# First attention of a four-layer kernel: split queries copied four batches at a time, shift rows by DMA, key groups prepared two slots later, a new order at the front

### What is the reference?

```python
q = (x @ Wq.T + bq).reshape(Bx, Nx, H, D)
k = (encoder_output @ Wk.T + bk).reshape(Bx, -1, H, D)
v = (encoder_output @ Wv.T + bv).reshape(Bx, -1, H, D)
scale = 1.0 / jnp.sqrt(jnp.asarray(D, x.dtype))
att = jnp.einsum('bnhd,bthd->bhnt', q, k) * scale
att = jax.nn.softmax(att, axis=-1)
y = jnp.einsum('bhnt,bthd->bnhd', att, v).reshape(Bx, Nx, C)
y = y @ Wp.T + bp
...
top_idx = jax.lax.top_k(pT, cap)   # the feed-forward block routes over the tokens of all batches
```

### What does the change do?

It does six things in the first attention. (1) `qrep` and `qparts` are laid out for four batches, and six transfers carry two pairs at once (the front still sends the first pair alone). (2) The shift rows of batches 1 to 31 go from `shiftT` to `qrep` by one DMA a batch, issued by SP, in place of the VectorE copy; TensorE's `shift_turn(b + 1)` now stands ahead of `maxima_scores(b + 2)`, and ScalarE's copy ahead of the slot's first exponential. (3) The keys of group g are computed and split from slot 6g-8 instead of 6g-10; the last two operations of the split come a slot later, and their transfers stand at fixed slots. (4) The front prepares four pairs instead of three. (5) SP's program is ordered by slot, and the loads of later stages move in it. (6) Some zero fills change engine or place, and the second part of the output biases loads later. The arithmetic is the same.

```diff
@@ -86,24 +86,26 @@
 VSLOTS = 3
-SPARE = (("k", 0), ("v", 0), ("k", 1), ("v", 1), ("k", 2), ("v", 2), ("k", 3), ("v", 3), ("v", 4), ("k", 4), ("v", 5), ("k", 5), ("v", 6), ("v", 7))
-KEYS_AT = {max(0, 6 * g - 10): g for g in range(1, KGROUPS)}
+SPARE = (("k", 0), ("v", 0), ("k", 1), ("v", 1), ("k", 2), ("v", 2), ("v", 3), ("k", 3), ("v", 4), ("k", 4), ("v", 5), ("v", 6), ("k", 5), ("v", 7))
+KEYS_IN = {1: (1, 0), 2: (1, 1), 6: (2, 0), 7: (2, 1), 13: (3, 0), 14: (3, 1), 18: (4, 0), 19: (4, 1), 25: (5, 0), 26: (5, 1)}
+KEYS_AT = {max(0, 6 * g - 8): g for g in range(1, KGROUPS)}
 VALUES_AT = {4 * v - 3: v for v in range(1, NB // VGROUP)}
 VROWS = 32
-QRING = 4
-LEAD = 3
+QUADS = NB // 4
+QRING = 2
+LEAD = 4
 XL = D + NE
-X_PARTS = ((0, 2), (2, 8), (8, 16), (16, 24), (24, 32))
+X_PARTS = ((0, 2), (2, 10), (10, 16), (16, 24), (24, 32))
 X_GROUP = (0, 1, 2, 3, 3)
...
 L0X_SHAPES = (
-    (BF16, NPAIR, 2, KRING, NT), (F32, VSLOTS * VGROUP, D), (BF16, QRING, NPAIR, 2 * P), (F32, 2, NH, P), (F32, 2, NH, VROWS),
+    (BF16, NPAIR, 2, KRING, NT), (F32, VSLOTS * VGROUP, D), (BF16, QRING, NPAIR, 4 * P), (F32, 2, NH, P), (F32, 2, NH, VROWS),
     (F32, KGROUP * NT), (F32, KGROUP * NT), (BF16, NPART, KGROUP * NT), (F32, 2 * P), (F32, 2 * P),
-    (BF16, 2, NPART, 2 * P), (F32, 2 * P), (F32, D), (F32, P), (BF16, P), (BF16, SROWS), (F32, 2, D), (F32, 2, P),
+    (BF16, 2, NPART, 4 * P), (F32, 2 * P), (F32, D), (F32, P), (BF16, P), (BF16, SROWS), (F32, 2, D), (F32, 2, P),
     (F32, 2, D), (F32, D), (F32, NE))
...
@@ -323,8 +326,9 @@
                          lg_ps=1, lg=1, q0=1, qrest=1, q1=1, q2=1, xb=1)
-        q_in = [book.stage(-(-(STEPS_ALL - r) // QRING), **{f"q_in{r}": 16 * len(TERMS)}) for r in range(QRING)]
-        l0x = book.stage(NB, s_ps=3, smax=3, shift0=1, shift1=1, shiftT_ps=1, shiftT=1, shift=1, st_ps=4, p=4, vb=1,
+        q_in = [book.stage(QUADS // QRING, **{f"q_in{r}": 16 * len(TERMS)}) for r in range(QRING)]
+        shift_in = [book.stage(NB // 2 - 1 + r, **{f"shift_in{r}": 16}) for r in range(2)]
+        l0x = book.stage(NB, s_ps=3, smax=3, shift0=1, shift1=1, shiftT_ps=1, shiftT=1, st_ps=4, p=4, vb=1,
                          av_ps=1, pt_act=1, pt_ps=1, rden=1, o=1, oT_ps=1, oT=1, y_ps=1, xup=1)
@@ -488,10 +492,21 @@
             e.tensor_tensor(rest, whole, part(0), ALU.subtract).then_inc(l0k["krest"], 1)
+
+        def end_of_keys(e, g):
+
+            b0, b1 = key_group(g)
+            n = (b1 - b0) * NT
+            rest = krest[:, 0:n]
+            part = lambda k: kparts[:, k, 0:n]
             l0k.wait(e, "krest", 0, g + 1)
...
             e.tensor_tensor(part(2), rest, part(1), ALU.subtract).then_inc(l0k["k2"], 1)
+
+        def query_part(s, part):
+
+            return qparts[:, s // 2 % 2, part, s % 2 * 2 * P:(s % 2 + 1) * 2 * P]
...
@@ -756,18 +772,26 @@
                 if g < KSLOTS:
-                    e.wait_ge(s_vinit, g + 1)
+                    e.wait_ge((s_vinit, s_const)[g], (1, 6)[g])
                 else:
...
-            def queries_in(s):
-
-                if s >= QRING:
-                    l0x.wait(e, "st_ps", 2 * (s - QRING) + 1, 4)
+            def queries_in(n, first, last, done):
+
+                if n >= QRING:
+                    l0x.wait(e, "st_ps", 4 * (n - QRING) + 3, 4)
+                cols = slice(2 * P * first, 2 * P * (last + 1))
                 for t, (part, _) in enumerate(TERMS):
-                    l0q.wait(e, f"q{part}", s, 1)
-                    e.dma_start(qrep[t:TROWS:len(TERMS), s % QRING, :, :], qparts[:, s % 2, part, :]).then_inc(q_in[s % QRING][f"q_in{s % QRING}"], 16)
+                    l0q.wait(e, f"q{part}", 2 * n + last, 1)
+                    e.dma_start(qrep[t:TROWS:len(TERMS), n % QRING, :, cols], qparts[:, n % 2, part, cols]).then_inc(done, 16)
+
+            def shift_to_queries(b):
+
+                cols = slice(b % 4 * P, b % 4 * P + P)
+                l0x.wait(e, "shiftT", b, 1)
+                e.dma_start(qrep[TROWS:P, (b // 4) % QRING, :, cols], over(shiftT[TROWS:P, :], 1, NPAIR))\
+                    .then_inc(shift_in[b % 2][f"shift_in{b % 2}"], 16)
@@ -778,37 +802,37 @@
             load("l0x", *LOADS["l0x"])
+            load("ctx", *LOADS["ctx"])
             shift_rows(0)
-            load("ctx", *LOADS["ctx"])
             keys_in(0, 0)
-            queries_in(0)
-            load("gb", *LOADS["gb"])
-            queries_in(1)
-            shift_rows(1)
+            queries_in(0, 0, 0, s_first_q)
             part_of_x(2)
-            queries_in(2)
-            load("ctx2", *LOADS["ctx2"])
-            for s in range(LEAD, STEPS_ALL + LEAD):
-                b = 2 * (s - LEAD)
-                if s == LEAD + 1:
-                    keys_in(1, 1)
-                for half in range(2):
-                    if (b - 2 * half) % KGROUP == 0 and KSLOTS <= (b - 2 * half) // KGROUP + 1 < KGROUPS:
-                        keys_in((b - 2 * half) // KGROUP + 1, half)
-                if is_pair(s):
-                    queries_in(s)
-                if s == LEAD:
-                    keys_in(1, 0)
-                if s in (LEAD, LEAD + 1):
-                    part_of_x(s - LEAD + 3)
-                if s == LEAD + 2:
+            load("gb", LOADS["gb"][0])
+            queries_in(0, 1, 1, q_in[0]["q_in0"])
+            queries_in(1, 0, 1, q_in[1]["q_in1"])
+            for b in range(NB):
+                if is_batch(b + 1):
+                    shift_to_queries(b + 1)
+                if b % 4 == 0 and 2 <= b // 4 + 1 < QUADS:
+                    n = b // 4 + 1
+                    queries_in(n, 0, 1, q_in[n % QRING][f"q_in{n % QRING}"])
+                if b in KEYS_IN:
+                    keys_in(*KEYS_IN[b])
+                if b == 0:
+                    shift_rows(1)
+                    load("ctx2", *LOADS["ctx2"])
+                if b in (3, 5):
+                    part_of_x(3 + b // 5)
+                if b == 9:
+                    load("gb", *LOADS["gb"][1:])
+                if b == 10:
                     load("sel", *LOADS["sel"])
-                if s == LEAD + 3:
+                if b == 11:
                     load("cg", *LOADS["cg"])
-                if s == LEAD + 4:
+                if b == 15:
                     load("kg", *LOADS["kg"])
-                if LEAD + 5 <= s < LEAD + 13:
-                    load("l0f", LOADS["l0f"][s - LEAD - 5])
+                if b in (9, 11, 15, 17, 21, 22, 23, 27):
+                    load("l0f", LOADS["l0f"][(9, 11, 15, 17, 21, 22, 23, 27).index(b)])
@@ -913,13 +937,16 @@
                 plus(q32, front_psum(), b03[:, 0:1], l0q, "qT")
-                if s >= 2:
-                    q_in[(s - 2) % QRING].wait(e, f"q_in{(s - 2) % QRING}", (s - 2) // QRING, 16 * len(TERMS))
-                plus(qparts[:, s % 2, 0, :], front_psum(), b03[:, 0:1], l0q, "q0")
+                if s >= 4 and s % 2 == 0:
+                    q_in[s // 2 % QRING].wait(e, f"q_in{s // 2 % QRING}", (s // 2 - 2) // QRING, 16 * len(TERMS))
+                plus(query_part(s, 0), front_psum(), b03[:, 0:1], l0q, "q0")
...
                 l0x.wait(e, "shiftT_ps", b, 1)
-                l0x.wait(e, "shift", b - 1, 1)
+                if b == 1:
+                    e.wait_ge(s_first, 5)
+                elif b > 1:
+                    shift_in[(b - 1) % 2].wait(e, f"shift_in{(b - 1) % 2}", (b - 2) // 2, 16)
                 copy(shiftT[TROWS:P, :], ps[TROWS:P, 3, 0:P], l0x, "shiftT")
@@ -951,9 +978,9 @@
             tokens(0)
+            queries(0)
             e.wait_ge(s_vinit, 1)
             half_keys_in(e, 0, 1)
-            queries(0)
             e.wait_ge(s_w["l0z"], 16 * len(LOADS["l0z"]))
@@ -961,12 +988,14 @@
             shift_turned(0)
+            tokens(3)
+            queries(3)
             def slot(b, s, u):
+                if is_batch(b + 1):
+                    shift_turned(b + 1)
                 if is_batch(b):
                     exponential(b, 0)
-                if is_batch(b + 1):
-                    shift_turned(b + 1)
                 if is_batch(b):
@@ -1365,13 +1394,15 @@
             def query_cols(b):
-                return (b // 2) % QRING, slice(b % 2 * P, b % 2 * P + P)
+                return (b // 4) % QRING, slice(b % 4 * P, b % 4 * P + P)
...
                 ring, cols = query_cols(b)
-                if b % 2 == 0:
-                    q_in[ring].wait(e, f"q_in{ring}", b // 2 // QRING, 16 * len(TERMS))
+                if b == 0:
+                    e.wait_ge(s_first_q, 16 * len(TERMS))
+                elif b % 4 == 0 or b == 2:
+                    q_in[ring].wait(e, f"q_in{ring}", b // 4 // QRING, 16 * len(TERMS))
                 g = b // KGROUP
@@ -1390,7 +1421,10 @@
                 if k == 0:
-                    l0x.wait(e, "shift", b, 1)
+                    if b:
+                        shift_in[b % 2].wait(e, f"shift_in{b % 2}", (b - 1) // 2, 16)
+                    else:
+                        e.wait_ge(s_first, 5)
```

(50 more changed lines are left out.)

### What did one profiled run look like?

How to read it: one execution, slowest core, us unless ns; L and a number is a source line. 1 busy time by engine, 2 the same in 40 slices (tenths; PEclk the granted TensorE clock), 3 DMA queues, 4 the chain that set the end, 5 groups by cost and what they waited for, 6 DMA issues and landing times.

```text
span 670.7 us, 12663 instructions; the slowest of 8 cores (655.0 to 670.7 us)
## 1 busy us (share of the span) xinstructions
PE 584.8 (87%) x4545; PEld 468.0 (70%) x4545; DVE 374.2 (56%) x1163; ACT 280.2 (42%) x656; POOL 207.7 (31%) x343
## 2 busy tenths in 40 slices
PE   3895968989895787899899977999999999789998
PEld 2564756767673576785799965676777777479897
DVE  5574847778884864349622243655555464683311
ACT  2272646757774343356511231323223112455443
POOL 6546635655632110001910022446001124340000
PEclk9895987979998795979955887999998799699999
DMA  7642522232310162371000034000000000000000
GB/s 159 152 134 74 124 76 75 78 88 76 87 37 15 54 204 64 103 229 32 1 1 0 1 131 120 1 1 0 1 1 1 8 4 0 1 1 0 1 10 8
DMA packets 44007, 36.17 MB, mean 54 GB/s; under 512 B 7805, under 2 KB 38213, under 8 KB 43818
## 3 DMA queue, kind: packets, MB, share of 16 engines
q1 hardware_dynamic: 42938, 34.81, 18.9%
q10 hardware_dynamic: 1008, 0.56, 0.3%
HBM read 24.85 MB, written 0.26 MB: 37 GB/s over the span
## 4 chain that ended last, share of the span: by engine, by line
PE 51%; DVE 7%; ACT 3%; DMA 3%; issue 2%; POOL 1%; DVEq 0%; ACTq 0%; POOLq 0%
PE ps L1258 48%; PE ps L1262 3%; DMA arena<-bfly_dn_dram 2%; DMA arena<-bfly_up_dram 1%; DVE xl L2494 1%; ACT arena L880 1%; DVE arena L2333 1%; DVE arena L2441 1%; ACT arena L851 0%; ACT arena L1045 0%; DVE st L2324 0%; POOL arena L2976 0%; DVE nmx L2128 0%; DVE smx L2123 0%; POOL rstd L2924 0%
## 5 line engine op out<-in xcount | busy, mean ns | idle before, releaser
L1258 PE MATMUL ps<-arena 77*32 77x128 f32 (+12 forms) x3568 | 437.4, 304 | 30.3 <-issue 6.2
L1258 PEld LDWEIGHTS ps<-arena 128*128 128x128 f32 (+7 forms) x3568 | 348.0, 161 | 95.6 <-issue 40.0
L851 ACT ACTIVATE arena<-ps 128x256 f32<-128x256 f32 (+5 forms) x185 | 63.7, 367 | 71.8 <-PE ps L1262 35.7
L929 ACT ACTIVATE arena<-ps 77x512 f32<-77x512 f32 x128 | 75.2, 592 | 43.8 <-PE ps L1258 42.3
L1262 PE MATMUL ps<-eye,arena 128*128 128x128 f32 (+1 forms) x298 | 59.6, 307 | 24.9 <-issue 7.4
L1262 PEld LDWEIGHTS ps<-eye,arena 128*128 128x128 f32 (+1 forms) x298 | 38.0, 155 | 47.0 <-issue 30.3
L2206 DVE TENSOR_REDUCE smx<-ps 128x6 f32<-128x462 f32 (+1 forms) x96 | 52.3, 573 | 7.0 <-PE ps L1258 6.3
L456 POOL TENSOR_TENSOR veps<-mv,eps 128x2 f32<-128x2 f32 (+1 forms) x12 | 2.7, 227 | 128.7 <-DVE mv L444 128.7
L1239 ACT ACTIVATE arena<-ps,b 128x256 f32<-128x256 f32 x64 | 26.9, 471 | 25.4 <-PE ps L1258 25.0
L2600 DVE TENSOR_TENSOR arena<-ps,arena 128x384 f32<-128x384 f32 x24 | 13.4, 558 | 35.7 <-PE ps L1258 35.7
L1140 ACT ACTIVATE arena<-ps 128x336 f32<-128x336 f32 (+1 forms) x40 | 12.3, 351 | 41.6 <-PE ps L1262 41.6
(11 more groups left out here) (288 smaller groups left out, 744.3 us busy)
## 6 DMA issues: line engine op xcount, KB each, us to landing
arena<-arena SPq DMA_DIRECT2D x96, 64.0 KB, 2.1
arena<-arena SPq DMA_DIRECT2D x54, 57.8 KB
arena<-w_dram SPq DMA_DIRECT2D x8, 256.0 KB, 3.2
arena<-w_dram SPq DMA_DIRECT2D x1, 2048.0 KB, 9.7
arena<-bfly_up_dram SPq DMA_DIRECT2D x7, 256.0 KB, 3.2
arena<-bfly_dn_dram SPq DMA_DIRECT2D x7, 256.0 KB, 2.8
xl<-x_dram SPq DMA_DIRECT2D x3, 512.0 KB, 4.6
arena<-wkv_dram SPq DMA_DIRECT2D x1, 1024.0 KB, 8.0
```

Of the source, the lines that this page charges most:

```text
L851: e.activation(out_, in_, ACT.Copy).then_inc(s[name], 1)
L929: e.activation(PT0[0:NT, b % 2, 4 * k:4 * k + 4, :].rearrange("p h q -> p (h q)"), ps[0:NT, st_bank(b, k), :], ACT.Exp, scale=HD ** -0.5). ...
L1258: return e.matmul(o_, lhsT, rhs, start=start, stop=stop)
```

### How long did it take before?

| | |
|---|---|
| time, median of 3 | 671.88 us (671.02 to 672.67) |
| the profiled execution | 672.46 us, span of core 0 670.7 us |
| spans of the 8 cores | 655.0 to 670.7 us; core 0 670.7, core 3 663.4, core 7 662.4 |
| granted TensorE clock, core 0 | 0.891 (others 0.900 to 0.917) |
| core 0 busy | PE 584.8 us, DVE 374.2, ACT 280.2, POOL 207.7 |
| slots of the first attention, core 0 | about 35 to 205 us |

### Faster or slower?

The kernel now needs 1.3% less time.

| | before | after |
|---|---|---|
| time, median | 671.61 us (671.02 to 672.67) | 663.87 us (660.53 to 709.48) |
| ratio, with its 95% interval | | 0.9874 (0.9833 to 0.9916) |
| the profiled execution, its span | 672.46 us, core 0 670.7 us | 665.09 us, core 3 663.3 us |
| spans of the 8 cores, their mean | 655.0 to 670.7, 660.0 us | 644.9 to 663.3, 651.8 us |

The kernel became 1.3% faster, about 8 us. Executions in which one die was disturbed are left out of the ratio.

What follows compares the result with a forecast made beforehand. The prediction took TensorE as the bound, but held up, busy 146.0 of 170 us; 21 us of stall and clock gained minus 6 us for the shift's new path gave 15 us, so 657 us, range 645 to 672 us.

Steps and rivals of the forecast that it cites:

- The step that was right: At the key splits in the 32 slots: splitting from slot 6g-8 nearly ends GpSimd's four waits, 27.3 us, longest 11.0 us.
- its 21 us of stall and clock: Around the two long stalls: about 15 us of idle time given back, plus 6 us from the low clock.
- The sum: Over the first attention: 21 us gained minus 6 us lost gives 15 us, so 657 us.
- Its negative terms: Shift's new path: some 3 us of stall each at slots 10 and 11, about 1 us at the front, totalled as 6.
- Its block of twelve loads: At slots 10 and 11: SP issuing a block of twelve loads was taken to last 8 us.
- The 173 matmuls: In 10 us stretches: an undisturbed one was said to hold 173 matmuls, against 58 after a stall at clock 0.50.
- the relief of VectorE: In the 32 slots: VectorE loses its shift copies, worth nothing, as at 121.4 of 170 us it sets no end.
- the transfer's 2.8 us: In each slot: 0.66 us issue plus 2.1 us landing fits 5.3 us while SP is free, even behind six query issues.
- The strongest way against the forecast: In most slots: shift transfers queue, TensorE waits about 1 us, clock falls, ending near 678 us; chance of slower 0.12.
- The blocks of loads: At slots 10 and 11: SP issuing a block of loads costs some 3 us of stall each.
- The front: Before the slots: the shift's new path costs about 1 us at the front.

### Why the direction was right and the gain half of the forecast

Forecast was 657 us, 15 us less than before; measured was 663.9 us, 8 us less. The measured time lies in the stated range of 645 to 672 us.

**The main cause.** The stage became shorter because the parts of the key groups are now copied out in time. In the kernel before, on core 0, TensorE stopped twice at each of the first two key groups: for the keys themselves (3.27 and 2.89 us) and a few microseconds later for the value copies (2.91 and 2.55 us) of GpSimd, which had stood for the same key transfers. The granted clock was 0.50 in the 10 us from 55 us and again in the 10 us from 95 us.

```profile
52.98 0.82 PE L1258 MATMUL ps<-arena 96*128 96x154 bf16 x8 [3.27 <-issue]
56.93 2.67 PE L1258 MATMUL ps<-arena 77*32 77x128 f32 x36 [2.91 <-POOL arena L2839]
...
94.47 1.19 PE L1258 MATMUL ps<-arena 96*128 96x154 bf16 x8 [2.89 <-issue]
98.42 2.67 PE L1258 MATMUL ps<-arena 77*32 77x128 f32 x36 [2.55 <-POOL arena L2839]
```

The last transfers that both engines stood for at 94.5 us had been issued at 88.81 us. In the changed kernel those of the same key group are issued at 74.39 us on core 0, TensorE has no stop for keys, and the stretch from the first to the last projection is 151.9 us instead of 168.8 us in the mean of the cores.

```profile
88.81 4.02 SPq L471 DMA_DIRECT2D arena<-arena  x6
94.53 0.57 POOL L488 CAST arena<-arena 128x462 bf16<-128x462 f32 x1 [9.80 <-DMA arena<-arena]
```

```profile
74.39 3.92 SPq L475 DMA_DIRECT2D arena<-arena  x6
```

**The step that was right, and what it lacked.** The prediction held that GpSimd's wait before each key split stalled TensorE, behind it the value copies, and that splitting the keys two slots later would end it. With that alone done in the kernel before, GpSimd's wait on the transfers went from 26.4 to 29.8 us a core to none, the stops for value copies were gone, and the stretch fell from 168.8 to 160.3 us. But the prediction gave all of its 21 us of stall and clock to this wait, and it was half of it. The key transfers themselves stood as late as before (89.00 us): TensorE now stopped for them for 7.08 us, because SP had a set of query transfers and nine loads for a later layer ahead of them. With those loads and the twelve before them moved behind as well, the transfers were issued at 78.58 us, this stop was gone, the stretch was 156.5 us, and the last projection came at 200.0 us, as early as with the whole change (200.2 us). The loads moved alone gave 0.8 us of the stretch, with GpSimd still standing for 23.5 to 26.2 us. So two edits of order are enough to end the stage as early as the whole change does, in one profiled execution of each.

They are not the only way there. With the keys put back two slots earlier in the changed kernel, GpSimd waited 9.8 to 11.7 us on the transfers, yet the stretch was 153.6 us, 1.7 more: the rest of the change alone takes 15.2 us off, with the same key transfers issued at 73.50 us. How this splits between fewer query issues, fixed slots for the key transfers and the front's four pairs was not tried.

**The sum.** Its negative terms are 3 + 3 + 1 = 7 us and not 6, which makes 14 us and 658 us. Its block of twelve loads, put at 8 us by the price of other transfers, takes 5.7 us on core 0 of the kernel before. The 173 matmuls that it took for an undisturbed stretch are the most that any shows; the other stretches of core 0 of the kernel before at a clock of 1.00, from 45 to 205 us, hold 130 to 149.

**The shift rows by transfer.** The prediction counted the relief of VectorE as worth nothing, and the transfer's 2.8 us as hidden in a slot of 5.3 us, even behind six query issues; by its own rows that last case takes 4.0 + 2.8 = 6.8 us and does not fit. With the copy back on VectorE, whose busy time then rose from 110.0 to 126.2 us in 170 (core 0), the stretch did not grow but fell from 151.9 to 149.7 us: the exchange of copy for transfer cost 2.2 us in all. The strongest way against the forecast, about 1 us of wait in most slots and 678 us, did not come: TensorE waited for shift transfers two to four times a core, 1.9 to 5.7 us in all.

**The blocks of loads.** Forecast were two stops of 3 us, at slots 10 and 11, because SP would be busy issuing loads when the shift rows are ready. Each core of the changed kernel has one such stop, of 1.7 to 4.6 us (2.9 in the mean); on core 3 it is 2.66 us, and after it four matmuls take 0.65 us, where eight took 0.79 us just before:

```profile
94.90 0.79 PE L1287 MATMUL ps<-arena 128*77 128x128 bf16 x8
98.34 0.65 PE L1287 MATMUL ps<-arena 128*77 128x128 bf16 x4 [2.66 <-DMA arena<-arena]
```

SP's timeline of the same core shows the shift rows of batch 12 issued behind twelve loads and those of batch 13 behind ten (L793 is the shift transfer), and then ScalarE's that of the copy which makes the shift rows of batch 12:

```profile
86.06 0.64 SPq L793 DMA_DIRECT2D arena<-arena  x1
86.75 0.59 SPq L753 DMA_DIRECT2D before<-before_dram  x1
...
92.17 0.43 SPq L753 DMA_DIRECT2D hseg<-c_hseg_dram  x1
92.64 0.61 SPq L793 DMA_DIRECT2D arena<-arena  x1
...
99.54 0.65 SPq L793 DMA_DIRECT2D arena<-arena  x1
```

```profile
92.23 0.27 ACT L875 ACTIVATE arena<-ps 32x128 bf16<-32x128 f32 x1
```

The stop came, but not by the forecast mechanism. The rows were ready at 92.50 us and SP issued them at 92.64 us, so the block of issues held them up for 0.14 us (on six of the eight cores for at most that, on the other two for 1.1 and 1.6 us). What took long was the landing: 98.34 - 92.64 = 5.7 us, and 4.8 to 6.7 us over the cores, where the median of these transfers is 2.2 us. The loads just issued were then moving their data: in the 10 us from 95 us the DMA engines were busy for 0.66 of the time. That the data and not the issues of the loads made it late is the likely reading; no run separates them. The prediction named shift transfers that queue behind large loads, but only as the strongest way against its forecast. The term was also too large: with the loads issued one a slot, the stretch fell by 1.3 us, not 6.

**The front.** Forecast was 1 us; the first projection came 4.3 us later in the mean (44.1 to 48.4 us). This is the term that was most too small. Core 0 of the changed kernel shows three parts: the fourth pair's turn, queries and logits stand ahead of slot 0; the first maxima wait for the first queries; and TensorE waits again for the shifts of batch 2, after which 44 matmuls take 3.53 us, where the same 44 take 2.21 us a slot later. How the 4.3 us divide between them was not tried.

```profile
22.69 1.21 PE L1287 MATMUL ps<-arena 96*128 96x154 bf16 x8 [1.52 <-DMA arena<-arena]
...
26.92 1.22 PE L1287 MATMUL ps<-arena,w0q 128*128 128x256 f32 x2 [0.47 <-ACT arena L875]
...
44.17 0.23 PE L1287 MATMUL ps<-eye,arena 128*32 128x128 bf16 x1 [1.04 <-DVE arena L2258]
44.33 3.53 PE L1287 MATMUL ps<-arena 96*128 96x154 bf16 x44
...
51.82 2.21 PE L1287 MATMUL ps<-arena 96*128 96x154 bf16 x44
```

**From the stage to the time.** Up to here the total was near, with some luck, as errors of both signs met. For the stretch 21 - 6 = 15 us were forecast and 16.9 us came, for the front 1 us against and 4.3 us came: 14 us forecast and 12.7 us measured at the last projection. What the prediction left unsaid is that the end moves with the stage, and in the profiled executions that step failed by 4.5 us. The part of the kernel behind the stage took 447.1 us before and 451.5 us after, in the mean of the profiled executions. Nothing ties that to the change: in six more kernels with the same work behind the stage it took 446.1 to 451.6 us, in no order with the stage (446.1 us for the shortest but one, 451.6 us with the keys later alone). It varies by core, too, and the time is that of the slowest core. In the changed kernel's profiled execution that is core 3, whose later part took 663.3 - 199.8 = 463.5 us, while core 1's took 644.9 - 195.7 = 449.2 us. The mean of the eight spans is 649.7 us over two executions of the changed kernel. That is 14 us below the 663.6 us of ten executions of the kernel before that were taken at another time, but 10 us below the 660.0 us of the kernel before in the execution compared first, so how much of the stage's gain arrives is known only roughly. The time of the slowest core varies by as much as the gain.

### What carries over to other kernels?

When an engine that issues transfers in program order serves several streams, the late stream is found by asking what stands ahead of its issue: here key parts that were ready waited for query issues and for loads of which nothing was used for more than 100 us. Remove one stall and look for the next that stood behind it before adding up what the first is worth; two edits of order ended the stage as early as a rebuilt layout. A transfer can also be late that was issued at once, if the data of large loads are under way: look at the time from issue to landing, too. With eight cores of which the slowest counts, compare kernels by a mark at the end of the changed stage and by the mean span, as the time itself can move by more than the change does.

### What did the runs show of the hardware?

TensorE's clock differs between cores that run the same code, also where the profile shows no idle time of TensorE. Two cores of the changed kernel's profiled execution, 325 to 345 us, core 0 and core 3 (columns as above):

```profile
325.00:345.00 20.00, 19.92 (x159) 18.12 (x157) 6.32 (x14) 5.84 (x10) 0.00 (x0) 0.93 0.00 1
```

```profile
325.00:345.00 20.00, 20.00 (x93) 18.48 (x93) 4.28 (x9) 3.56 (x6) 0.00 (x0) 0.50 0.00 1
```

Both are busy throughout, one at a mean granted clock of 0.93 and one at 0.50, which is 1.2 GHz, for all of the 20 us; they get through 159 and 93 matmuls, in the same layer though not at the same instruction. Cores 4 and 6 show the same 93 matmuls at 0.50, but their spans are 650.1 and 650.9 us against 663.3 us of core 3, so these 20 us are a part of what made core 3 the slowest and not all of it. The Trainium skill, "TensorE: Matmul & The Clock Gate", Part 1: The HAM clock gate, says that the gate's timing does not restart with the kernel, so that the same kernel can show different numbers of matmuls at the low clock; the two cores agree in kind. It also says that the default state is throttled and that activity releases the throttle; core 3, busy for 20.00 of 20.00 us at 0.50, does not agree, and the measurement decides.

An issue by SP took 0.6 to 0.8 us for transfers from and to the arena, and hardly more for twice the bytes: six query transfers of 64 KB took 3.97 us before, and six of 128 KB took 3.80 to 4.54 us after on core 0 where nothing held them up. They landed 2.1 us (64 KB) and 2.4 us (128 KB) after the issue, in the median. A shift transfer of 64 KB landed 2.2 us after its issue in the median of the changed kernel, and 4.8 to 6.7 us after it in the one case a core where 22 loads were issued around it.
